# Causal attention stream: norm roots on GpSimd, last row operations on GpSimd and ScalarE, long VectorE blocks divided, second batch's return earlier

**Trace summary.** How to read it: one execution, slowest core, us unless ns; L and a number is a source line. 1 busy time by engine, 2 the same in 40 slices (tenths; PEclk the granted TensorE clock), 3 DMA queues, 4 the chain that set the end, 5 groups by cost and what they waited for, 6 DMA issues and landing times. The chain is left out here.

```text
span 2219.7 us, 25786 instructions
## 1 busy us (share of the span) xinstructions
PE 1637.7 (74%) x8296; PEld 1002.8 (45%) x8296; DVE 949.2 (43%) x2612; ACT 733.1 (33%) x1298; POOL 643.0 (29%) x1014
## 2 busy tenths in 40 slices
PE   5898989899996794558767772799999433335993
PEld 3333333333334473334434431688888323224772
DVE  3466666666655554155645552011110356540111
ACT  2365565566562042124333441122222000001120
POOL 3434454453103544304130311322210122104202
PEclk8899999999996797669878885799999755557997
DMA  5533232313207153415141300556555100004432
GB/s 163 88 54 47 37 46 37 59 30 49 40 1 167 23 143 87 52 24 77 25 53 22 47 11 10 178 181 196 196 186 174 55 29 29 29 10 143 131 134 85
DMA packets 155045, 174.78 MB, mean 79 GB/s; under 512 B 30632, under 2 KB 138717, under 8 KB 154913
## 3 DMA queue, kind: packets, MB, share of 16 engines
q1 hardware_dynamic: 138113, 145.13, 27.4%
q0 software_dynamic: 14208, 25.53, 4.8%
q10 hardware_dynamic: 2592, 2.49, 0.4%
HBM read 111.00 MB, written 23.36 MB: 61 GB/s over the span
## 5 line engine op out<-in xcount | busy, mean ns | idle before, releaser
L1830 DVE TENSOR_REDUCE ctxat_mx<-banks 128x1 f32<-128x512 f32 x512 | 333.7, 686 | 190.7 <-PE banks L1608 190.0
L1778 ACT ACTIVATE ctxat_probs<-banks 128x1024 f32<-128x1024 f32 x256 | 260.9, 1023 | 172.6 <-PE banks L1629 167.6
L1079 ACT ACTIVATE mx_hidden<-banks,mx_b 128x256 f32<-128x256 f32 (+1 forms) x248 | 120.9, 487 | 447.7 <-PE banks L1054 447.7
L1066 PE MATMUL banks<-mx_w,mx_hidden 128*128 128x256 f32 (+1 forms) x1120 | 251.2, 382 | 4.0 <-ACT mx_hidden L1079 1.2
L1054 PE MATMUL banks<-mx_xt,mx_w 128*128 128x256 f32 (+1 forms) x992 | 239.6, 401 | 9.1 <-DMA mx_b<-in_m_b 9.1
L1066 PEld LDWEIGHTS banks<-mx_w,mx_hidden 128*128 128x128 f32 (+1 forms) x1120 | 202.9, 184 | 46.1 <-ACT mx_hidden L1079 10.2
L1054 PEld LDWEIGHTS banks<-mx_xt,mx_w 128*128 128x128 f32 x992 | 191.6, 194 | 52.4 <-issue 14.5
L1608 PE MATMUL banks<-ctxat_ks,ctxat_qs 99*128 99x512 bf16 x512 | 189.1, 388 | 30.2 <-DVE ctxat_mx L1830 25.7
L2398 DVE TENSOR_REDUCE causal_mx<-banks 128x1 f32<-128x128 f32 (+3 forms) x256 | 119.3, 487 | 126.2 <-PE banks L2175 121.3
L1629 PE MATMUL banks<-ctxat_qs,ctxat_ks 101*128 101x512 bf16 x512 | 153.8, 382 | 0.6 <-ACT ctxat_probs L1778 0.5
L987 POOL DMA_INDIRECT mx_xg<-tokens,mx_ids x70 | 69.0, 986 | 273.1 <-PE banks L1040 225.8
(11 more groups left out here) (509 smaller groups left out, 2643.8 us busy)
## 6 DMA issues: line engine op xcount, KB each, us to landing
mx_w<-in_m_w SPq DMA_DIRECT2D x62, 1024.0 KB, 6.2
ctxat_ks<-ctxat_kp SPq DMA_DIRECT2D x96, 128.0 KB
ctxat_qs<-ctxat_qp SPq DMA_DIRECT2D x96, 128.0 KB, 4.1
results<-mx_res SPq DMA_DIRECT2D x62, 128.0 KB, 1.7
causal_ks<-causal_kp SPq DMA_DIRECT2D x48, 128.0 KB, 5.1
causal_qs<-causal_qp SPq DMA_DIRECT2D x48, 128.0 KB, 7.1
results<-expert_res SPq DMA_DIRECT2D x46, 128.0 KB, 2.1
mx_b<-in_m_b SPq DMA_DIRECT2D x31, 128.0 KB, 7.3
```

The costliest lines, as they stand in the source:

```text
L1066: ins = nc.tensor.matmul(m.ps[0:tiles[t], 6 + u % 2, 0:D], k["hidden"][:, i % 2, f, starts[t]:starts[t] + tiles[t]], k["w2"][:, i % 2, f, ...
L1079: nc.scalar.activation(k["hidden"][:, i % 2, f, :], m.ps[:, 2 + n % 4, 0:rows], ACT.Relu, bias=k["b1"][:, i % 2, f:f + 1]).then_inc(k["rel ...
L1778: nc.scalar.activation(k["probs"][:, u % 4, :, :], m.ps[:, at:at + 2, :], ACT.Exp)\
L1830: v.tensor_reduce(k["mx"][:, g % 2, n // HG % NT, n % HG:n % HG + 1], m.ps[:, u % 2, :], AX_X, ALU.max)\
```

**Old kernel.**

| what | value |
|---|---|
| median of 3 runs | 2229.1 us (2224.49 to 2233.87) |
| the profiled execution's own time | 2221.29 us |
| its span | 2219.7 us |
| TensorE matmul busy | 1637.7 us (74%) |
| VectorE busy | 949.2 us (43%) |
| ScalarE busy | 733.1 us (33%) |
| GpSimd busy | 643.0 us (29%) |
| first and last start of a causal row maximum | 955.8 us, 1325.4 us |
| first start of a causal score matmul for a maximum | 936.3 us |

**Reference program.**

```python
x = x + _L2_xcond_ref(ctx_1024, _layernorm(x, axis=-1), _lenS2, condB_pt, L2_xcond_W_a, L2_xcond_W_c)
x = x + _L2_ffn_ref(_layernorm(x, axis=-1), ...)
...
    # _L2_xcond_ref
    score = jnp.where(mask[:, None, :], -1000000000.0, einsum('nqh,hk,nlk->nql', decoder_h_t, W_a, encoder_outputs))
    align = jax.nn.softmax(score, axis=2) * gauss[:, None, :]
    context = jnp.einsum('nql,nlh->nqh', align, encoder_outputs)
    return jnp.tanh(jnp.concatenate([context, decoder_h_t], axis=2) @ W_c.T)
...
    # _L2_ffn_ref, 16 heads of 16
    wei = jnp.einsum('bhtf,bhsf->bhts', q, k) * d ** (-0.5)
    wei = jax.nn.softmax(jnp.where(mask, wei, -jnp.inf), axis=-1)
    attn = jnp.einsum('bhts,bhsf->bhtf', wei, v)
    y = x + layernorm(attn.transpose(0, 2, 1, 3).reshape(b, t, d), ln1_g, ln1_b)
    logits = y.reshape(-1, d) @ gate_W
    topv, topi = jax.lax.top_k(logits, K)
    w = jax.nn.softmax(topv, axis=-1)
    ...
```

**Patch.** Batch 1's return and restore are placed among batch 0's opening steps. The three inverse roots of each batch are computed on GpSimd; the norm of the attention is applied on ScalarE and its gain and shift on GpSimd. Statistics, softmax and routing blocks of VectorE are cut into two or more steps with units of "max" between them, and later steps stand further behind. The normed rows have three buffers in place of two, and one turned buffer goes.

```diff
+    RN = 3
+    FIRST_RETURN, FIRST_RESTORE = (-79.5, -79.1, -66.5, -64.5), (-66.9, -64.9, -57, -55)
...
-        if j:
+        if j == 1:
             for n in range(2 * NT):
-                order.put(at - 104 + 4 * n, "return", j, n)
+                order.put(FIRST_RETURN[n // 2] + 0.1 * (n % 2), "return", j, n)
             for t in range(NT):
-                order.put(at - 95 + 7 * t + 0.5, "restore", j, t)
-        order.put(at - 71, "lstat", j)
-        order.put(at - 70, "lroot", j)
-        order.put(at - 67, "lapply", j)
+                order.put(FIRST_RESTORE[t], "restore", j, t)
+        elif j:
+            for n in range(2 * NT):
+                order.put(at - 114 + 4 * n, "return", j, n)
+            for t in range(NT):
+                order.put(at - 105 + 7 * t + 0.5, "restore", j, t)
+        for h in range(2):
+            order.put(at - 81 + h, "lstat", j, h)
+            order.put(at - 71 + 1.5 * h, "lapply", j, h)
+        order.put(at - 79.9, "lroot", j)
...
-        order.put(at - 40, "stat", j)
-        order.put(at - 39, "root", j)
-        order.put(at - 36, "apply", j)
+            order.put(at - 48.5 + 1.5 * c, "stat", j, c)
+            order.put(at - 36.5 + 1.5 * c, "apply", j, c)
+        order.put(at - 46.9, "root", j)
...
-        order.put(at + 94, "pshift", j)
-        order.put(at + 94.5, "pstat", j)
-        order.put(at + 95, "pnorm", j)
-        order.put(at + 97, "pcopy", j)
+        order.put(at + 80, "pshift", j)
+        for h in range(2):
+            order.put(at + 93.6 + 1.5 * h, "pstat", j, h)
+            order.put(at + 103.5 + 1.5 * h, "papply", j, h)
+            order.put(at + 103.6 + 1.5 * h, "pgain", j, h)
+        order.put(at + 95.2, "proot", j)
+        order.put(at + 110, "pcopy", j)
...
-            ("n", [P, 2, NT, D], F32), ("nt", [P, DC, S], F32), ("dl", [P, NT], F32), ("de", [P, NT], F32), ("lg", [P, NT, E2], F32),
+            ("n", [P, RN, NT, D], F32), ("dl", [P, NT], F32), ("de", [P, NT], F32), ("lg", [P, NT, E2], F32),
...
                 elif kind == "apply":
                     act.wait_ge(k["rooted"], j + 1)
-                    if j >= 2:
-                        act.wait_ge(k["pnormed"], j - 1)
-                    identity(k["n"][:, j % 2], j, k["shift"], k["rs"], k["applied"])
+                    if j >= RN:
+                        act.wait_ge(k["pnormed"], 2 * (j - RN + 1))
+                    identity(k["n"][:, j % RN], m.xs[:, j], n, k["shift"], k["rs"], k["applied"])
+                elif kind == "papply":
+                    act.wait_ge(k["prooted"], j + 1)
+                    identity(m.ys[:, j], m.ys[:, j], n, k["pshift"], k["prs"], k["papplied"])
...
-                elif kind == "pnorm":
-                    inverse_root(nc, link, k["lrs"][:], k["lmv"][:, :, 1], k["lhalf"][:], k["lscr"][:], k["lguess"][:])
-                    dve.wait_ge(k["pshifted"], j + 1)
-                    for t in range(NT):
-                        ins = v.scalar_tensor_tensor(m.ys[:, j, t, :], m.ys[:, j, t, :], k["lrs"][:, t:t + 1],
-                                                     k["n"][:, j % 2, t, :], ALU.mult, ALU.add)
-                    ins.then_inc(k["pnormed"], 1)
...
+            def root(out, shift, mv, done):
+                half, scr = k["half"][:], k["scr"][:]
+                link(g.tensor_copy(k["var"][:], mv[:, :, 1]))
+                link(g.tensor_scalar(half, k["var"][:], EPS, None, ALU.add))
+                link(g.tensor_scalar(out.bitcast(I32), half.bitcast(I32), -0.5, float(0x5F3759DF), ALU.mult, ALU.add))
+                link(g.tensor_scalar(half, half, -0.5, None, ALU.mult))
+                for _ in range(3):
+                    link(g.tensor_tensor(scr, out, out, ALU.mult))
+                    link(g.tensor_tensor(scr, scr, half, ALU.mult))
+                    link(g.tensor_scalar(scr, scr, 1.5, None, ALU.add))
+                    link(g.tensor_tensor(out, scr, out, ALU.mult))
+                link(g.tensor_tensor(shift, mv[:, :, 0], out, ALU.mult))
+                g.tensor_scalar(shift, shift, -1.0, None, ALU.mult).then_inc(done, 1)
...
+                elif kind == "pgain":
+                    pool.wait_ge(k["papplied"], upto("papply", j, n))
+                    pool.wait_ge(k["pshifted"], j + 1)
+                    mine = m.ys[:, j, 2 * n:2 * n + 2, :]
+                    link(g.tensor_tensor(mine, mine, m.ln1_g[:].unsqueeze(1).to_broadcast([P, 2, D]), ALU.mult))
+                    g.tensor_tensor(mine, mine, k["n"][:, j % RN, 2 * n:2 * n + 2, :], ALU.add).then_inc(k["pnormed"], 1)
```

More of the change, by code:

```diff
@@ L1959, in causal_phase @@
         at = UNITS * j
-        if j:
+        if j == 1:
             for n in range(2 * NT):
-                order.put(at - 104 + 4 * n, "return", j, n)
+                order.put(FIRST_RETURN[n // 2] + 0.1 * (n % 2), "return", j, n)
             for t in range(NT):
-                order.put(at - 95 + 7 * t + 0.5, "restore", j, t)
-        order.put(at - 71, "lstat", j)
-        order.put(at - 70, "lroot", j)
-        order.put(at - 67, "lapply", j)
-        for c in range(DC):
[L1969 to L1973, removed]
-        for c in range(DC):
-            order.put(at - 46 + 2 * c + 0.3, "lout", j, c)
-            order.put(at - 44 + 2 * c + 0.5, "ladd", j, c)
-        order.put(at - 40, "stat", j)
-        order.put(at - 39, "root", j)
-        order.put(at - 36, "apply", j)
+                order.put(FIRST_RESTORE[t], "restore", j, t)
[8 more added lines that the diff above has]
+        order.put(at - 79.9, "lroot", j)
+        for c in range(DC):
+            order.put(at - 68 + 2 * c + 0.3, "lturn", j, c)
+        order.put(at - 63.7, "lscore", j)
+        order.put(at - 62.5, "lsoft", j)
+        order.put(at - 61.5, "lshift", j)
+        order.put(at - 59.5, "lsum", j)
+        order.put(at - 58.5, "lweigh", j)
+        order.put(at - 55.7, "lal", j)
+        for c in range(DC):
+            order.put(at - 52 + 2 * c + 0.3, "lout", j, c)
+            order.put(at - 50 + 2 * c + 0.5, "ladd", j, c)
+            order.put(at - 48.5 + 1.5 * c, "stat", j, c)
+            order.put(at - 36.5 + 1.5 * c, "apply", j, c)
+        order.put(at - 46.9, "root", j)
         for c, (n_at, k_at, q_at, v_at) in enumerate(((-33, -28, -25, -16), (-31, -22, -19, -13))):
@@ L1998, in causal_phase @@
             order.put(at + LAG + 7 + 4 * v + 0.2, "value", j, v)
-        order.put(at + 94, "pshift", j)
-        order.put(at + 94.5, "pstat", j)
-        order.put(at + 95, "pnorm", j)
-        order.put(at + 97, "pcopy", j)
-        for c in range(DC):
[L2004 to L2009, removed]
+        order.put(at + 80, "pshift", j)
[5 more added lines that the diff above has]
+        order.put(at + 110, "pcopy", j)
+        for c in range(DC):
+            order.put(at + 115 + 2 * c + 0.3, "pturn", j, c)
+        order.put(at + 120.3, "plogit", j)
+        order.put(at + 121.5, "pchoose", j)
+        order.put(at + 122.5, "pindex", j)
+        order.put(at + 123.5, "phot", j)
+        order.put(at + 126.3, "prank", j)
+        order.put(at + 127.5, "pweigh", j)
+        order.put(at + 128.5, "pplace", j)
+        order.put(at + 129.5, "ptarget", j)
+        order.put(at + 130, "pscatter", j)
     order.close()
@@ L2099, in _ @@
                 if kind == "lturn":
-                    pe.wait_ge(k["lapplied"], j + 1)
+                    pe.wait_ge(k["lapplied"], 2 * (j + 1))
                     bank = take_bank(kind, j, n)
@@ L2220, in _ @@
                 elif kind == "pturn":
-                    pe.wait_ge(k["pnormed"], j + 1)
+                    pe.wait_ge(k["pnormed"], 2 * (j + 1))
                     bank = take_bank(kind, j, n)
@@ L2247, in _, with identity @@
         def _(act):
-            def identity(out, j, shift, rs, done):
-                for t in range(NT):
-                    ins = nc.scalar.activation(out[:, t, :], m.xs[:, j, t, :], ACT.Identity, bias=shift[:, t:t + 1],
+            def identity(out, src, h, shift, rs, done):
+                for t in (2 * h, 2 * h + 1):
+                    ins = nc.scalar.activation(out[:, t, :], src[:, t, :], ACT.Identity, bias=shift[:, t:t + 1],
                                                scale=rs[:, t:t + 1])
@@ L2261, in _ @@
                         act.wait_ge(k["plogged"], order.before("plogit", kind, j, n))
+                    if order.before("v", kind, j, n):
+                        act.wait_ge(k["vmul"], order.before("v", kind, j, n))
                     nc.scalar.activation(turned_rows[:, n, :], bank_of(kind, j, n), ACT.Copy).then_inc(k["lnt_out"], 1)
@@ L2275, in _ @@
                     act.wait_ge(k["rooted"], j + 1)
-                    if j >= 2:
-                        act.wait_ge(k["pnormed"], j - 1)
-                    identity(k["n"][:, j % 2], j, k["shift"], k["rs"], k["applied"])
+                    if j >= RN:
[4 more added lines that the diff above has]
```

(76 more changed lines are left out.)

26 lines of the change are left out of this document (13 added, 13 removed).

**Effect.** The kernel now needs 1.6% less time.

The changed kernel takes 2191.37 us (median of 4 runs, 2189.30 to 2197.98) against 2227.3 us before: a ratio of 0.9837, with a 95% interval of 0.9812 to 0.9861. The profiled execution took 2191.36 us, its span 2189.7 us. First the head of the page after.

The account below looks back on a forecast made before the run. The prediction took the causal phase to be bound by in-order queues holding each other up, not one busy engine. Its terms, -19.4 - 20 + 9 + 3 or about -27 us, gave 2202 us, range 2180 to 2226 us.

Parts of the forecast that it names:

- two slower roots: Opening of the causal phase: batch 0's two roots on GpSimd cost about 3 us more each than on VectorE.
- I count the whole 19.4 us as gained: Opening: issuing batch 1's return before GpSimd's splits removes TensorE's whole 19.4 us wait for the first row maximum.
- The two stalls named: Steady part: ScalarE's 26.7 us buffer wait in two turns and twelve 2.7 us roots blocking VectorE's maxima; 20 us gained.
- about 55 us: Steady part: the forecast's total for the stalls there, of which it counted 20 us as gained because slack hides part.
- one slower root: End: the last batch's root on GpSimd in place of VectorE, about 3 us more.
- four GpSimd products: End: the last norm's two halves add four GpSimd products of 1.15 us, some 3 us beyond the VectorE operations replaced.
- The price of a root: Roots on GpSimd: 18 dependent small operations at 0.2 to 0.5 us each, 4 to 9 us in place of 2.7.
- The strongest way to the other side: Small GpSimd operations cost about 1 us, a root 18 us; time about 2240 us; slower by over 0.5%: chance 0.08.

**Why the prediction was right in its sum and wrong in two of its terms.**

The forecast was 2202 us in 2180 to 2226, faster by 27 us; 2191 us was measured, 35.9 us less than before. That the sum came out so near is partly luck, because two errors went opposite ways. The opening was to give 13.4 us (19.4 less two slower roots) and gave 1.0; the steady stretch was to give 20 us and gave 42.0; the end was to cost 6 us and cost 5.9.

- **The opening was wrong, by the step "I count the whole 19.4 us as gained".** The forecast saw that batch 1's restore kept VectorE from the first maximum, and that the change takes it out of the way. So it does: with the early return alone, all else as before, the opening (from the block's start to the first maximum) fell from 79.4 to 60.6 us. But the change also puts batch 1's first root on GpSimd, behind batch 0's splits, and batch 1's transposes ahead of batch 0's first scores. TensorE waits for them, and the opening stays at 78.4 us. With only that root placed ahead of the splits it is 65.1 us, with all norm work back on VectorE 60.2 us. The forecast looked at what left VectorE and not at what the new list of steps puts ahead of the first scores on TensorE.
- **The steady stretch was mis-sized: 20 us forecast, 42.0 us measured (first to last maximum, 369.7 to 327.7 us).** The two stalls named (ScalarE's wait for a buffer, the roots on VectorE; "about 55 us", by the forecast's own rows 53 or 59) were there. But the wait for the buffer is not a cost of its own: while ScalarE waits 13.4 us for the norm, VectorE runs that norm in one 8 us piece and no maximum moves either. A third buffer alone took away all 20 us of TensorE's waits for exponentials, raised those for maxima by 11 us and shortened the stretch by 6.5 us. What the forecast left out is the rest of the order. Three steps, each measured by a kernel on top of the last, make the 42.0 us: third buffer and early return in the old order 18.0 us (351.7 us), cut VectorE blocks with the new places 11.2 us (340.5 us; with the blocks put together again at the new places it is 351.1 us), and the norm work off VectorE 12.8 us (327.7 us). The split belongs to this order, and it is rough: TensorE's waits for the row transfers of the maxima are 12.8 us in the kernel before and 5.6, 2.4 and 10.3 us after the three steps. Without these waits the three steps would be 10.8, 8.0 and 20.7 us, an estimate that takes each as lost time; how far they belong to the order or are chance is not shown.
- **The clock was left out.** TensorE's matmul busy time fell by 19.2 us, nearly half of the gain in the stretch; some 2 us of that are eight transposes that moved into the opening. Windows of the kernel before around one ScalarE wait (length, busy time and instructions of TensorE's matmuls, its weight loads, VectorE, ScalarE and GpSimd, granted clock as a share of 2.4 GHz, DMA share, GB/s):

```profile
1070.00:1080.00 10.00, 6.26 (x45) 3.27 (x42) 8.33 (x32) 2.99 (x6) 0.00 (x0) 0.78 0.00 0
1080.00:1085.00 5.00, 1.38 (x6) 0.52 (x4) 4.67 (x16) 0.00 (x0) 0.00 (x0) 0.50 0.00 0
1085.00:1090.00 5.00, 0.00 (x0) 0.00 (x0) 4.42 (x18) 1.03 (x3) 0.00 (x0) 0.50 0.03 10
1090.00:1095.00 5.00, 3.53 (x16) 1.40 (x17) 0.00 (x0) 2.61 (x7) 0.00 (x0) 0.50 0.29 96
1095.00:1100.00 5.00, 5.00 (x43) 3.26 (x42) 2.46 (x7) 3.51 (x8) 0.00 (x0) 0.89 0.02 5
```

  The granted clock has begun to fall before 1080 us, where TensorE waited 1.65 and 2.10 us for maxima; it is 0.50 (1.2 GHz) through the long wait and in the 5 us in which that ends and TensorE is busy for 3.53 us, and 0.89 in the next 5 us. So matmuls next to a stall are slower too. The Trainium skill, "TensorE: Matmul & The Clock Gate", section "Part 1: The HAM clock gate", says that the throttled state is the default and that activity releases it; the rows agree. Taking this one wait away did not give the clock back, though: with a third buffer alone the granted clock of the stretch stayed (0.81 to 0.82) and the matmuls were busy 280.8 us, against 276.5 us. Nor does the mean clock say all: at 0.84 both, the matmuls were busy 273.9 us in the old order with buffer and return, 262.7 us with the undivided blocks at the new places. How much of the 19.2 us is the clock is not shown.
- **The end was right:** some 6 us more were forecast (one slower root, four GpSimd products), 5.9 us measured (last maximum to the next stage, 56.7 to 62.6 us). With the roots alone back on VectorE the end was 2.2 us shorter, with all norm work back 6.5 us.
- **The price of a root was right:** 18 small GpSimd operations at an estimated 0.2 to 0.5 us; measured 5.2 us, about 0.29 us each, against 2.7 us on VectorE. The strongest way to the other side, 1 us for each small operation, did not come.

The main cause of the measured outcome is thus the shorter steady stretch, and what makes the kernel faster on balance is the new order, the third buffer and the early return, not the move of the norm work: with all norm work back on VectorE, 29.2 of the 42.0 us remain (18.8 of 39.5 by the estimate without the row transfers), and the opening and the end are shorter. The move of the norm work to GpSimd and ScalarE wins 12.8 us there and loses 18.2 us in the opening and 6.5 us at the end; with all of it undone the block takes 456.8 us against 468.7 us, and the ratio to the kernel before is 0.9804 (0.9781 to 0.9828) against 0.9837 (0.9812 to 0.9861). The block's stretches say that the move costs 12 us net; the ratios' intervals overlap and do not settle it by themselves.

One thing stays open. Half of the move seems to help nothing: with only the three roots back on VectorE the steady stretch is 344.1 us, with only the attention norm back there 346.9 us, both longer than with everything back (340.5 us). The first of these differences is no larger than one wait: TensorE waits 10.1 us for a row transfer of the maxima with the roots back, 2.4 us with everything back. The second (5.8 us for such transfers) is explained only in part.

**What to carry to other kernels.**

Where every engine walks one ordered list, an operation moved to a slower, otherwise idle engine also takes a place in that engine's queue: ask what stands ahead of it there, and which first step of another engine now waits for it. Price a cure by what still waits when the stall is gone: here a third buffer ended 20 us of waits and gave 6.5 us, because another engine was held by the same work. Try the cheap cures before the move between engines: a third buffer and an earlier gather gave 0.3% and 1.0% alone and 1.3% together, of 1.6% in all. At the two ends of a stream little overlaps: here the opening took 78.4 us with the norm work on the slower engines and 60.2 us with it on VectorE, the end 62.6 and 56.1 us, while the middle preferred the move (327.7 against 340.5 us).

**What the hardware showed that was not expected.**

A small VectorE operation can be held by GpSimd. In the kernel before:

```profile
876.96 3.51 POOL L2476 MEMSET causal_v<- 128x4096 f32 x1
880.53 0.31 POOL L2477 MEMSET causal_v<- 128x128 f32 x1
```

```profile
878.32 2.17 DVE L83 TENSOR_SCALAR causal_lhalf<-causal_lmv 128x4 f32<-128x4 f32 x1
```

The 128x4 operation takes 0.16 to 0.17 us later in the same kernel; here it lasts 2.17 us, until 880.49, just after GpSimd's long fill ends at 880.47. It lasts 2.04 to 2.18 us beside that fill in all eight kernels that run this root on VectorE. The Trainium skill, "SBUF — State Buffer", section "Who interferes with whom", says that such a VectorE operation can take a port pair that it shares with GpSimd, and that whichever starts first keeps the pair for its whole instruction; the row agrees. More GpSimd work beside VectorE can thus have a price of its own, which none of these runs measured.

A small transfer can land late beside GpSimd's scatters. In the changed kernel the 8 KB row transfer of the maxima, issued at 1149.26 us between the eight scatters of the routing table, had moved its packets by 1151.9 us, but the last count of its semaphore came at 1162.68 us, and TensorE stood for 9.27 us. The same transfer issued at 1093.0 us, away from the scatters, had landed 1.9 us later. With all norm work on VectorE, in the same place between the scatters, it took 6.5 us. What holds the count up is not shown.
